# K weight from ScalarE's DMA queue, its scale ahead of other work, and short products on TensorE before the first K tile

## The diff under test

The four loads of the K weight move from SyncE's queue, where they stood between x tiles 1 and 2, to ScalarE's queue, ahead of its first work; SyncE now issues x tiles 0 to 3 in a row. On ScalarE the squares of chunks 0 and 1 stand ahead of the high part of x tile 0. On VectorE the square of chunk 2 stands ahead of the normalising of tile 0, the sum of squares ahead of the low part of tile 0, and the scale ahead of the statistics of tile 2; the scale is announced before its reciprocal is taken; the low part of the weight is cut after its first chunk. TensorE gets 40 + 8 + 12 + 12 = 72 products of the identity with itself (128 columns each) around the two first turnings, and the sum over partitions stands ahead of the first turning.

```diff
--- before.py
+++ after.py
@@ -359,12 +359,8 @@
                 sp.wait_ge(out_ready, t + 1)
                 sp.dma_start(out[t * P:(t + 1) * P, :], yy[:, t % 3, :]).then_inc(out_stored[t % 3], 16)
 
-            load_x(0)
-            load_x(1)
-            for k in range(KC):
-                sp.dma_start(raw[:, 0, k, :], raw_source(("k", 0))[:, k, :]).then_inc(k_landed[k], 16)
-            load_x(2)
-            load_x(3)
+            for t in range(TPC):
+                load_x(t)
             load_row(bk_row, b_k, bk_landed)
             load_piece(("g", 0))
             sp.dma_start(cost, cos_t).then_inc(table_t_landed, 16)
@@ -641,14 +637,16 @@
                 act.wait_ge(down_ready, t + 1)
                 nc.scalar.activation(gg[:, t % TPC, :], gg[:, t % TPC, :], ACT.Silu, scale=-1.0).then_inc(g_ready, 1)
 
-            xn_high(0)
+            for k in range(KC):
+                act.dma_start(raw[:, 0, k, :], raw_source(("k", 0))[:, k, :]).then_inc(k_landed[k], 16)
             sum_squares("k", 0)
             sum_squares("k", 1)
+            xn_high(0)
             xn_high(1)
             evacuate_turned(0)
             weight_high("k")
+            xn_high(2)
             evacuate_turned(1)
-            xn_high(2)
             for t in range(NT):
                 if t + LAG < NT:
                     xn_high(t + LAG)
@@ -751,8 +749,10 @@
                 c, r = SC[kind], root[:, sum_cols(kind)]
                 take_sums(r, kind, 0.5, TINY)
                 root_power(r)
-                then(dve.tensor_scalar(scl[:, c:c + 1], r[:, 0:1], ROOT_OFFSET, 2.0 ** 15, ALU.mult, ALU.mult))
-                dve.reciprocal(inv[:, c:c + 1], scl[:, c:c + 1]).then_inc(scale_ready, 1)
+                dve.tensor_scalar(scl[:, c:c + 1], r[:, 0:1], ROOT_OFFSET, 2.0 ** 15, ALU.mult, ALU.mult)\
+                    .then_inc(scale_ready, 1)
+                dve.wait_ge(scale_ready, SPLIT.index(kind) + 1)
+                then(dve.reciprocal(inv[:, c:c + 1], scl[:, c:c + 1]))
 
             def weight_low(kind, k0=0, k1=KC):
                 hi, lo = split_of(kind)
@@ -978,19 +978,20 @@
                             .then_inc(out_ready, 1)
 
             statistics(0)
+            k_square(2)
             normalise(0)
             statistics(1)
-            xn_low(0)
-            k_square(2)
-            normalise(1)
             squared = k_square(3)
             dve.wait_ge(dve_done, squared)
             add_squares("k")
+            xn_low(0)
+            normalise(1)
+            piece_scale("k")
+            statistics(2)
+            weight_low("k", 0, 1)
             xn_low(1)
-            statistics(2)
-            piece_scale("k")
             normalise(2)
-            weight_low("k")
+            weight_low("k", 1, KC)
             statistics(3)
             xn_low(2)
             for t in range(NT):
@@ -1073,9 +1074,13 @@
                     wait_b_free(b - NB)
                 return ring_b[b % NB]
 
+            def keep_warm(count):
+
+                pe.wait_ge(ident_ready, 1)
+                for _ in range(count):
+                    pe.matmul(ring_b[0][:, 0:P], ident[:, :], ident[:, :], start=True, stop=True)
+
             def transposes(t):
-                if t == 0:
-                    pe.wait_ge(ident_ready, 1)
                 wait_xn_low(pe, t)
                 pe.wait_ge(xn_hi_ready, t + 1)
                 if t >= 1:
@@ -1203,9 +1208,13 @@
                         terms += [(hi, wo_hi[:, m, :]), (hi, wo_lo[:, m, :]), (lo, wo_hi[:, m, :])]
                     products(dst[:, :], terms).then_inc(b_full, 1)
 
+            keep_warm(40)
+            sum_partitions("k")
+            keep_warm(8)
             transposes(0)
-            sum_partitions("k")
+            keep_warm(12)
             transposes(1)
+            keep_warm(12)
             for t in range(NT):
                 k_tile(t)
                 if t + 2 < NT:
```

## What the kernel has to compute

```python
xn = _layernorm(x, axis=-1)
# attention
QKV = jnp.einsum('bsd,ed->bse', X, W_in) + b_in          # X = xn
Q, K, V = jnp.split(QKV, 3, axis=-1)
Q = rope(Q, rot_dim)
K = rope(K, rot_dim)
A = jnp.sum(feature_map(K) * V, axis=-2)                 # feature_map: x / |x|
Y = A[:, None, :] * Q
Y = jnp.einsum('bsd,ed->bse', Y, W_out) + b_out
s = Y + X
# FFN, weights rounded to float8_e4m3fn
gate = silu(qmm(xn, gate_w, gate_scale))
up = qmm(xn, up_w, up_scale)
g = silu(qmm(gate * up, down_w, down_scale))
out = x + s * g
```

## Baseline

| what | value |
|---|---|
| median of 3 runs | 468.47 us (466.18 to 468.94) |
| profiled execution, its own time | 467.03 us |
| span of the trace | 465.2 us |
| granted TensorE clock, mean | 0.989 |
| TensorE busy | 433.8 us (93%) |
| VectorE, ScalarE, GpSimd busy | 55%, 44%, 38% |
| TensorE busy, 200 to 300 us | 99.84 of 100 us |
| TensorE busy, 40 to 100 us | 50.66 of 60 us |
| granted clock, 30 to 35 us | 0.66 |
| last VectorE work ahead of the take of K tile 0 (normalising x tile 3) | 17.88 us, 0.53 us long |

### Profiler output for the unedited kernel

How to read it: one execution, slowest core, us unless ns; L and a number is a source line. 1 busy time by engine, 2 the same in 40 slices (tenths; PEclk the granted TensorE clock), 3 DMA queues, 4 the chain that set the end, 5 groups by cost and what they waited for, 6 DMA issues and landing times.

```text
span 465.2 us, 5797 instructions
## 1 busy us (share of the span) xinstructions
PE 433.8 (93%) x2070; PEld 199.7 (43%) x2078; DVE 257.8 (55%) x435; ACT 205.3 (44%) x386; POOL 176.1 (38%) x206
## 2 busy tenths in 40 slices
PE   2879888699998999999999999999999999999995
PEld 1334334244454444444444444444444444444442
DVE  5887788877789797946345401343640134355116
ACT  4655765553677755944235341014435111353410
POOL 2598898777553333706200072120006413000400
PEclk9989999799999999999999999999999999999999
DMA  7952017022022222021400000140000005000002
GB/s 249 332 203 55 24 50 243 2 92 90 1 92 91 92 91 84 8 90 53 130 1 0 0 1 0 35 147 1 0 2 0 0 1 182 1 0 0 1 0 90
DMA packets 15436, 29.48 MB, mean 63 GB/s; under 512 B 1712, under 2 KB 1712, under 8 KB 15408
## 3 DMA queue, kind: packets, MB, share of 16 engines
q1 hardware_dynamic: 15408, 29.12, 19.1%
HBM read 24.92 MB, written 4.19 MB: 63 GB/s over the span
## 4 chain that ended last, share of the span: by engine, by line
PE 79%; DVE 8%; ACT 6%; issue 4%; POOL 2%; DMA 1%; SPq 0%; DVEq 0%; ACTq 0%; POOLq 0%
PE ring_b L1117 32%; PE ring_a L1117 29%; PE ring_b L1187 8%; PE ring_b L1186 8%; DVE msum L818 2%; DVE work L834 1%; DMA raw<-w_qk_t 1%; DVE bn L705 1%; ACT fu L578 1%; ACT yy L547 1%; ACT xt_lo L528 1%; ACT xt_hi L527 1%; DVE wg L826 1%; DVE wu L826 1%; ACT wd L563 1%
## 5 line engine op out<-in xcount | busy, mean ns | idle before, releaser
L610 ACT ACTIVATE work<-ring_a,ngs 128x512 f32<-128x512 f32 x48 | 33.0, 687 | 112.5 <-PE ring_a L1117 112.5
L1117 PE MATMUL ring_b<-xt_hi,wu 128*128 128x512 f16 x192 | 72.8, 379 | 0.6 <-DVE wu L826 0.6
L1187 PE MATMUL ring_b<-wd,fu 128*128 128x512 bf16 x192 | 72.8, 379 | 0.4
L1117 PE MATMUL ring_b<-xt_lo,wu 128*128 128x512 f16 x192 | 72.8, 379 | 0.0
L1117 PE MATMUL ring_a<-xt_lo,wg 128*128 128x512 f16 x192 | 72.8, 379 | 0.0
L1117 PE MATMUL ring_a<-xt_hi,wg 128*128 128x512 f16 x192 | 72.8, 379 | 0.0
L1186 PE MATMUL ring_b<-wd,fu 128*128 128x512 bf16 x184 | 69.7, 379 | 0.9 <-ACT wd L563 0.9
L923 DVE TENSOR_TENSOR fu<-work,fu 128x512 f16<-128x512 f32 x36 | 24.9, 692 | 63.8 <-ACT fu L616 63.8
L1117 PE MATMUL ring_b<-fu 128*128 128x512 f16 x192 | 48.1, 404 | 3.4 <-DVE ring_b L860 3.4
L958 DVE TENSOR_TENSOR raw<-ring_b,ds_row 128x512 f32<-128x512 f32 x16 | 10.9, 690 | 70.3 <-PE ring_b L1187 70.2
L466 POOL TENSOR_TENSOR qtmp<-x_in,cosf 128x512 f32<-128x512 f32 x4 | 5.6, 1390 | 97.1 <-ACT x_in L589 97.1
(11 more groups left out here) (132 smaller groups left out, 778.5 us busy)
## 6 DMA issues: line engine op xcount, KB each, us to landing
x_in<-x SPq DMA_DIRECT2D x16, 256.0 KB, 3.2
raw<-x SPq DMA_DIRECT2D x16, 256.0 KB, 2.7
out<-yy SPq DMA_DIRECT2D x16, 256.0 KB, 2.1
raw<-gate_w SPq DMA_DIRECT2D x3, 1024.0 KB, 5.2
raw<-up_w SPq DMA_DIRECT2D x3, 1024.0 KB, 5.3
raw<-down_w SPq DMA_DIRECT2D x3, 1024.0 KB, 5.2
raw<-w_qk_t SPq DMA_DIRECT2D x4, 256.0 KB, 5.2
raw<-w_qk_t SPq DMA_DIRECT2D x1, 1024.0 KB, 6.1
```

The source lines that it names most:

```text
L610: nc.scalar.activation(silu_g[:, n % 2, :], ring_a[a % NA][:, :], ACT.Silu, scale=ngs[:, i:i + 1])\
L1117: last = pe.matmul(dst, lhs, rhs, start=start and n == 0, stop=stop and n == len(terms) - 1)
L1187: last = pe.matmul(dst[:, :], fu_lo[:, i, c:c + P], wd[:, i, :], start=False, stop=(i == IB - 1))
```

## Measured

Run time went up by 0.63%.

The changed kernel is slower: 470.78 us median of 6 runs (470.5 to 471.89) against 468.36 us for the kernel before (466.18 to 468.94), ratio 1.0063 with a 95% interval of 1.0043 to 1.0083. The ratio goes by means (470.94 against 468.01 us, 2.9 apart), the medians are 2.4 us apart. The profiled execution has a span of 468.7 us against 465.2.

The account below looks back on a forecast made before the run. The prediction took the start to be bounded by VectorE, and TensorE to have hardly any idle time after 100 us. It summed +0.7 (take) - 0.6 (clock) to about 0: 468.3 us, range 465.0 to 471.5.

Parts of the forecast that it names:

- the shift of the first K tile's take from PSUM: Start of the kernel: VectorE's take of the first K tile moves from 18.52 to about 19.2 us, 0.7 us lost.
- VectorE's list: VectorE's work between the square of K's third chunk and the first K tile's take: 11.9 us, from busy times.
- VectorE's list bounds the first take: At the start, VectorE, not TensorE, sets the first K tile's take: no earlier than the third chunk's landing + 11.9 us.
- The landing: K's third chunk complete after about 1.5 MB: 7.1 us by bandwidth, estimated 7.3; break even at 6.6.
- The clock at the first gram set: First 12 gram products on TensorE: up to 1.7 us back if the clock holds, chance a third, credited 0.6 us.
- The warm-up products: Products on TensorE that shorten the first K tile: worth about 0.1 us by themselves if VectorE's list keeps its length.
- The shift carries to the end: Both shifts, 0.7 us lost and 0.6 gained, should reach the end, as VectorE, ScalarE and GpSimd pace the K stage.

## Review

### Why the prediction was wrong

I forecast 468.3 us, a sum of about zero, between 465.0 and 471.5. The kernel took 470.78 us; the size lay inside that range, but it is a clear loss of 0.63% and not the balance that I had worked out. The step that failed is the size of the two terms: I put the shift of the first K tile's take from PSUM at 0.7 us, and it was 3.22; and I set 0.6 us for TensorE's clock against it, which no run shows. Of the missing 2.5 us of the first term, 1.9 are idle time inside VectorE's list, which I had taken to run without waits.

The main cause: on VectorE the square of the third K chunk was put ahead of the normalising of x tile 0, and so 1.95 us of x work that used to run while that chunk was on its way stood behind its landing. In the kernel before that work ran from 5.21 to 7.16 us and the chunk's square began at 7.88; in the changed kernel VectorE stood still for 2.91 us and squared the chunk at 7.97. Moving this one call in the kernel before, and nothing else, made it slower by 0.60% (0.44 to 0.77), as much as the whole change (0.63%, 0.43 to 0.83). Putting the old order back into the changed kernel, with the new queue and the 72 products kept, gave 0.9999 of the time before (0.9988 to 1.0009). The other changes of order cost something too: with the x work in front of the chunk and the rest of the new order kept, the ratio was 1.0019 (1.0005 to 1.0033). The parts don't add up, as the whole new order without queue and products gave 1.0053 (1.0035 to 1.0071).

**VectorE's list bounds the first take.** I said that the start is bounded by VectorE, that the new order puts the rest of its list behind the third chunk, and that the take comes no earlier than the landing plus that rest. This was right, and it is the mechanism of the loss.

**The landing: 7.3 forecast, 7.97 measured.** I let 1.5 MB go out at the bandwidth of the kernel before and got 7.1 us plus 0.2. The changed kernel moved faster than that, 183 GB/s to 5 us and 370 to 10 us, but it had moved 1.98 MB when the chunk was squared: SyncE, free of the weight's four loads, issued its loads behind the x tiles from 2.57 us on, where it had done so from 4.46, and their bytes went out beside the chunk's. Issued from 0.72 us on instead of 1.62, the weight came no earlier than before (7.88). Single executions scatter here: VectorE began the chunk's square between 7.55 and 8.24 us in five kernels with the old queue, and at 7.97 and 8.42 in the two with the new queue in which it waited for the chunk. The Trainium skill, "DMA: Bandwidth & Descriptors", section "Issuing engines are not separate DMA queues", says that transfers of different issuing engines run on the same 16 DMA engines and interleave, and that a second issuing engine saves only issue time. The trace agrees for the chunk, and for the first x tile, whose statistics began at 4.16 us instead of 3.25. That the sum rose from 301 to 370 GB/s between 5 and 10 us goes with the earlier issue of SyncE's later loads; whether anything beyond it raised the sum, no run here shows. This term was short by 0.7 us.

**VectorE's list: 11.9 us forecast, 13.77 measured.** This is the largest of the missed terms, 1.9 us. I added up busy time and took the list to run without waits. The busy time was right: 11.82 of the 13.77 us between the chunk's square and the take. The other 1.95 us are idle, 1.60 of them in three waits and the rest in small gaps: 0.45 us for GpSimd's root of tile 1, which was asked for right behind its statistics; 0.83 us for ScalarE's high weight, which had to wait for the copy of the turned tile 0 (0.59 us when the 72 products, eight of which stand ahead of the turning, were left out); and 0.32 us for K tile 0. In the old order other work stood between the asking and the answer. The new order brought the scale's own steps together, but where only the x work was put back in front of the chunk (old queue, no products), the take was still at 19.74 us, 1.2 us later than before; a wait of 0.81 us for the high weight is seen there too.

**The clock at the first gram set: 0.6 us credited, nothing seen.** I gave a chance of a third that the change keeps TensorE's clock up there, worth up to 1.7 us. In the changed kernel the 12 products took 3.95 us against 4.44 before, and the granted clock was 0.81 from 30 to 35 us and 0.85 from 35 to 40. With the old order put back into the changed kernel, and with only the chunk's square moved in the kernel before, they took 2.75 us, counted to the end of the last; the first gate product then stood 115.85 and 116.49 us behind the take, against 116.04 before. So the 1.7 us were gained on the set in these two kernels and no more than 0.2 of them arrived at the FFN. The trace with the old order put back shows the path that took over: from 29.62 to 38.98 us its chain of waits runs through GpSimd's rotation and not through the gram set:

```profile
30.77 1.14 POOL work L439
31.90 0.69 POOL work L440
32.59 0.70 POOL krn L442
```

GpSimd was busy for 4.75 of each 5 us from 25 to 40 us, in the kernel before as well. I had said myself that VectorE, ScalarE and GpSimd pace this stage, and that speaks against a credit for TensorE's clock: a faster set helps only as far as it is what the others wait for. Why the clock stayed up in these two kernels and not in the others is open.

**The warm-up products: 0.1 us forecast, about that.** Added alone to the kernel before they brought the last product of K tile 0 from 18.10 to 16.25 us, and the take from 18.52 to 18.32. The ratio was 0.9991 (0.9981 to 1.0000), so 0.4 us, with an interval that reaches zero. Most of their gain ends in idle time of TensorE, because VectorE came to the take only at 18.32 us. The Trainium skill, "TensorE: Matmul & The Clock Gate", section "Wait — 56ns, not 53.3ns?", puts the products of 512 columns 426.7 ns apart at 1.2 GHz and 215.7 at 2.4; the traces agree, with 0.43 and 0.22 us.

**The shift carries to the end.** Right: the distance from the take to the first gate product stayed at 115.8 to 116.5 us in eight kernels whose takes lie between 18.32 and 22.03 us.

The sum as it should have stood for the take is 0.7 (my net of the landing plus the list, against 18.5) + 0.7 (landing) + 1.9 (idle time in the list) = 3.3 us, measured 3.22. The timed loss is 2.4 us by medians (470.78 against 468.36) and 2.9 by means. The traces differ by 3.5 us, because the execution of the kernel before that was profiled took 467.03 us, 1.3 less than that median.

**The new queue** alone costs a little. Two kernels with the old order and all 72 products, one with the old queue and one with the new, differ by nothing else. The take goes from 18.32 to 19.16 us, and ten executions of each, timed in the same comparison, have medians of 466.95 and 467.41 us; the means are 0.39 us apart, with a 95% interval of about 0.1 to 0.7 us worked out from these times.

### What to carry to other kernels

Before a wait for a transfer, keep the work that needs nothing of it in front: an engine works off its list in order, so everything written behind an operation on late data waits too, even if that operation heads the critical path. Here moving it up past three calls cost their length, 1.95 us, and two new waits of 0.72 and 0.38 us. When an order is judged by sums of busy time, add for each operation the time from its input's request to its answer on the other engine; here such waits behind the landing came to 1.6 us in the changed kernel, against 0.2 before. A faster engine is worth little while its consumer's list ends later than it does (here its last product came 1.85 us earlier and the take 0.2): look at what ended the idle time ahead of the consumer's take.

### What the runs showed of the hardware

The column of the granted clock in the windows reads 1.00 in stretches where TensorE has just begun, although its products are apart as at the low level. In the kernel before it is 1.00 from 10 to 15 us, and the products of K tile 0 in that time stand 0.43 us apart (14.23, 14.66, 15.08); they are 0.22 us apart behind 17.88. In the changed kernel the 40 products of 128 columns at the start take 4.42 us, 0.11 each, at a listed 1.00, and the stretch from 10 to 15 us is listed with 0.50, with products of the same kind. The distance between the starts of the products is the safer reading.

With two issuing engines the first x tile came later: its statistics began at 4.16, 4.42 and 4.28 us in the three profiled kernels with the new queue, and at 3.25 to 3.52 us in the five with the old one.
